# First attention of a two-layer kernel: four batches in flight, two pairs of score banks

### Which function is being tuned?

```python
def _L0_xattn_ref(query, key, value, Wq, bq, Wk, bk, Wv, bv, Wo, bo):
    Q = (query @ Wq.T + bq).reshape(B, S, H, Hd).transpose(0, 2, 1, 3)
    K = (key @ Wk.T + bk).reshape(B, S, H, Hd).transpose(0, 2, 1, 3)
    V = (value @ Wv.T + bv).reshape(B, S, H, Hd).transpose(0, 2, 1, 3)
    scores = jnp.einsum('bhqd,bhkd->bhqk', Q, K) * scale
    attn = jax.nn.softmax(scores, axis=-1)
    out = jnp.einsum('bhqk,bhkd->bhqd', attn, V)
    return out.transpose(0, 2, 1, 3).reshape(B, S, D) @ Wo.T + bo

x = x + tanh(g_xattn[0]) * _L0_xattn_ref(_layernorm(x), ctx_1024, ctx_1024, ...)
x = x + tanh(g_ffn[0])   * _L0_ffn_ref(_layernorm(x), ...)
x = x + tanh(g_xattn[1]) * _L1_xattn_ref(_layernorm(x), ctx_1024, ...)
x = x + tanh(g_ffn[1])   * _L1_ffn_ref(_layernorm(x), ...)
```

### Which lines change?

Batches n-3 to n+5 are in flight in a step; by-query scores use two banks (`a`), by-key scores two others (`b`), and Q/K stacks, probabilities, maxima and Q/K low parts get more buffers. The query stack's copy moves from VectorE to ScalarE. The context is laid out transposed by the host, so its transposition and its copies out of PSUM go, and GpSimd splits it into two f16 parts. Some of TensorE's waits are left out where an earlier wait of the same queue implies them. GpSimd splits the second layer's weights over steps 8 to 27, one piece a step as before.

```diff
-    sp.dma_start(k.ctx_sb[:, some, :], A["ctx_1024"][some].rearrange("b t d -> t b d")).then_inc(landed, 16)
+    sp.dma_start(k.ctx_sb[:, some, :], A["ctx_1024"][:, some]).then_inc(landed, 16)
...
+    DEEP = 4
+    FIRST, LAST = -5, B + 3
+    LOOP = (1, 7)
...
+        def every_step(engine, step):
+            for n in range(FIRST, DEEP * LOOP[0]):
+                step(n, n, lambda ahead, n=n: 0 <= n + ahead < B)
+            with engine.Fori(*LOOP) as i:
+                for s in range(DEEP):
+                    step(DEEP * i + s, DEEP * LOOP[0] + s, lambda ahead: True)
+            for n in range(DEEP * LOOP[1], LAST):
+                step(n, n, lambda ahead, n=n: 0 <= n + ahead < B)
...
             @block.vector
-                    nc.vector.tensor_tensor(row(k.cT_lo, n), front_bank[:, P:2 * P], row(k.cT_hi, n), ALU.subtract).then_inc(T_lo_ready, 1)
-                    nc.vector.tensor_copy(stack[:, w, 0].rearrange("p j n -> p (j n)"), stack_bank[:, :]).then_inc(stack_q, 1)
+                def step(n, s, live):
+                        transposed_lo(n + 3)
+                        add_to_x(n - 3)
+                        maxima(n + 1, s + 1, 0)
+                        maxima_out(n)
+                        maxima(n + 1, s + 1, 1)
+                        divide(n - 2)
+                        maxima(n + 1, s + 1, 2)
+                        values(n, s, live(3))
+                        projected_lo(n + 3, s + 3)
+                        maxima(n + 1, s + 1, 3)
+                        heads_transposed(n - 2)
+                        statistics(n + 5, s + 5)
...
             @block.gpsimd
-                    nc.gpsimd.tensor_copy(xn[:, w, 1, :], row(k.ctx_sb, n)).then_inc(xn_ready, 1)
+                    nc.gpsimd.tensor_copy(row(k.cT_hi, b), row(k.ctx_sb, b)).then_inc(cT_hi_ready, 1)
+                    pool.wait_ge(cT_hi_ready, b + 1)
+                    nc.gpsimd.tensor_tensor(row(k.cT_lo, b), row(k.ctx_sb, b), row(k.cT_hi, b), ALU.subtract).then_inc(cT_ready, 1)
...
             @block.scalar
-                    nc.scalar.activation(row(k.cT_hi, n), front_bank[:, P:2 * P], ACT.Copy).then_inc(T_hi_ready, 1)
+                def step(n, s, live):
+                        for r in (2, 3):
+                            exponentials(n - 1, s - 1, r)
+                        stacked(n + 2, s + 2, 0, q_stacked, stack_q)
+                        projected_hi(n + 3, s + 3)
+                        for r in (0, 1):
+                            exponentials(n, s, r)
+                        stacked(n + 2, s + 2, 1, k_stacked, stack_k)
+                        sums_out(n - 1)
+                        transposed_hi(n + 4)
...
             @block.tensor
-                    pe.wait_ge(stack_k, n + 1)
-                    pe.wait_ge(exp_done, R * n + some[-1] + 1)
+                    if unit == 0:
+                        pe.wait_ge(stack_k, n + 1)
+                    if s >= 1 or unit:
+                        pe.wait_ge(max_ready, R * n + 2 * unit)
...
                 def score_by_key(n, s, unit):
                     if unit == 0:
                         pe.wait_ge(maxT_ready, n + 1)
+                    pe.wait_ge(exp_done, R * n + R + 2 * unit)
...
+                def step(n, s, live):
+                        score_by_query(n + 1, s + 1, 0)
+                        score_by_key(n - 1, s - 1, 1)
+                        transpose_maxima(n, s, live(1))
+                        transpose_sums(n - 2)
+                        project_values(n, s, live(3))
+                        stack_up(n + 2, s + 2, 0, q_stacked)
+                        project(n + 3, live(0))
+                        score_by_query(n + 1, s + 1, 1)
+                        score_by_key(n, s, 0)
+                        stack_up(n + 2, s + 2, 1, k_stacked)
+                        transpose_heads(n - 2, s - 2, live(0))
+                        weigh(n - 1, s - 1, live(0))
+                        transpose(n + 4, s + 4)
+                        project_heads(n - 2)
...
+    laid_out = {"ctx_1024": lambda a: a.transpose(2, 0, 1),
```

More of the change, by code:

```diff
@@ L41 @@
 SPLIT = 2 * E * I1 + 2 * H * HD1
-SPLIT_FROM = 6
-SPLIT_STEP = SPLIT // (2 * (PAIRS - SPLIT_FROM))
+SPLIT_FROM, SPLIT_TO = 8, 28
+SPLIT_STEP = SPLIT // (SPLIT_TO - SPLIT_FROM)
 ROW = P + 4
@@ L452, in first_attention @@
         T_lo = sb("T_lo", [P, P], F16)
-        qk_hi = sb("qk_hi", [P, 2, P], F16)
-        qk_lo = sb("qk_lo", [P, 2, P], F16)
-        stack = sb("stack", [P, 2, 2, 4, P], F16)
+        qk_hi = sb("qk_hi", [P, 2, 2, P], F16)
+        qk_lo = sb("qk_lo", [P, 2, 2, P], F16)
+        stack = sb("stack", [P, DEEP, 2, 4, P], F16)
         V = sb("V", [P, 2, H, G])
-        neg_max = k.norms.xn[:, 1, 0, 0, :]
+        neg_max = k.norms.xn[:, 1, 0]
         neg_maxT = sb("neg_maxT", [P, P], BF16)
-        probs = k.downT[:, 0:2].rearrange("p c e n -> p (c e n)").rearrange("p (r n) -> p r n", r=R)
+        probs = (k.downT[:, 0:2].rearrange("p c e n -> p (c e n)").rearrange("p (r n) -> p r n", r=R),
+                 k.M[:, :, :, :].rearrange("p a h n -> p (a h n)").bitcast(F32).rearrange("p (r n) -> p r n", r=R))
@@ L461, in first_attention @@
         sums = k.downT[:, 2].rearrange("p e n -> p (e n)")[:, 0:4 * P]
         inv = sb("inv", [P, H])
-        heads_out = sb("heads_out", [P, P])
-        headsT = sb("headsT", [P, P])
-        score_bank = [ctx.enter_context(nc.psum_tensor(f"l0_score{n}", [P, 512], F32)) for n in range(R)]
+        heads_out, headsT = (k.norms.xn[:, 0, w, 1, :] for w in range(2))
+        a_bank, b_bank = ([ctx.enter_context(nc.psum_tensor(f"l0_{name}{n}", [P, 512], F32)) for n in range(2)] for name in ("a", "b"))
@@ L494, in _ @@
                 nc.vector.memset(work[:, :, 3:4], EPS).then_inc(primed, 1)
+                nc.vector.memset(neg_max[:, :, :], 0.0).then_inc(primed, 1)
+                nc.vector.memset(V[:, :, :, :], 1.0).then_inc(primed, 1)
                 dve.wait_ge(k.x_landed, FIRST_LOADS)
-                dve.wait_ge(primed, 4)
-                def statistics(n, w):
-                    nc.vector.bn_stats(bn[:, w, :], row(k.x_sb, n)).then_inc(bn_done, 1)
+                nc.vector.tensor_scalar(bias_row[:, :], k.bo[:, 0, :], k.tg[:, 0:1], None, ALU.mult).then_inc(primed, 1)
@@ L500, in statistics @@
+                dve.wait_ge(primed, 7)
+                def statistics(n, s):
+                    if s == B // LOADS:
+                        dve.wait_ge(tokens_landed, TOKEN_LOADS)
+                    if s >= 2:
+                        dve.wait_ge(xn_ready, n - 1)
+                    nc.vector.bn_stats(bn[:, s % 2, :], row(k.x_sb, n)).then_inc(bn_done, 1)
                     alone(nc, dve, carrier, bn_done, n + 1)
-                    nc.vector.bn_aggr(stats[:, w, :], bn[:, w, :]).then_inc(stats_ready, 1)
+                    nc.vector.bn_aggr(stats[:, s % 2, :], bn[:, s % 2, :]).then_inc(stats_ready, 1)
@@ L549, in add_to_x @@
                     dve.wait_ge(bias_added, n + 1)
[L550 to L592, removed]
@@ L615, in _ @@
[L615 to L623, removed]
+                pool.wait_ge(primed, 7)
+                def step(n, s, live):
+                    if not live(5):
+                        return
+                    b, w = n + 5, (s + 5) % 2
+                    pool.wait_ge(stats_ready, b + 1)
+                    if s + 5 >= 2:
+                        pool.wait_ge(T_moved, b - 1)
+                    normalise(nc, pool, stats[:, w, :], row(k.x_sb, b), xn[:, w, 0, :], work[:, w, :], norm_step, 3 * b).then_inc(xn_ready, 1)
+                    nc.gpsimd.tensor_copy(row(k.cT_hi, b), row(k.ctx_sb, b)).then_inc(cT_hi_ready, 1)
+                    pool.wait_ge(cT_hi_ready, b + 1)
+                    nc.gpsimd.tensor_tensor(row(k.cT_lo, b), row(k.ctx_sb, b), row(k.cT_hi, b), ALU.subtract).then_inc(cT_ready, 1)
+                    pool.wait_ge(xn_ready, b + 1)
+                    nc.gpsimd.tensor_tensor(taker[:, 1:2], taker[:, 0:1], taker[:, 0:1], ALU.add)
+                    nc.gpsimd.tensor_tensor(row(k.x_sb, b), row(k.x_sb, b), bias_row[:, :], ALU.add).then_inc(bias_added, 1)
@@ L630, in split @@
                     nc.gpsimd.tensor_tensor(k.w_lo[:, some], k.w_raw[:, some], k.w_hi[:, some], ALU.subtract)
+                for n in range(FIRST, SPLIT_FROM):
+                    step(n, n, lambda ahead, n=n: 0 <= n + ahead < B)
                 pool.wait_ge(k.split_landed, 16 * 4)
[L633 to L636, removed]
+                with pool.Fori(SPLIT_FROM // DEEP, SPLIT_TO // DEEP) as i:
+                    for s in range(DEEP):
+                        step(DEEP * i + s, DEEP + s, lambda ahead: True)
+                        split(DEEP * i + s - SPLIT_FROM)
             @block.scalar
@@ L665, in sums_out @@
                     nc.scalar.activation(sums[:, :], sum_bank[:, :], ACT.Copy).then_inc(sums_ready, 1)
-                def step(n, w, first=False):
-                    if not first:
```

(176 more changed lines are left out.)

109 lines of the change are left out of this document (43 added, 66 removed).

### What did one profiled run look like?

One profiled execution on the slowest core, in us unless ns is written; L12 is line 12 of the kernel. 1 busy time (PEld: TensorE's weight loads), 2 busy tenths in 40 slices (PEclk: granted clock), 3 DMA queues, 4 the chain that ended last, 5 costly groups with the idle time before them and its releaser, 6 DMA issues. The chain is left out here.

```text
span 902.5 us, 32327 instructions
## 1 busy us (share of the span) xinstructions
PE 824.4 (91%) x10784; PEld 660.3 (73%) x10787; DVE 693.4 (77%) x2654; ACT 537.4 (60%) x1136; POOL 482.6 (53%) x914
## 2 busy tenths in 40 slices
PE   4888888888858999699999999999999999979996
PEld 2666666666647888488888888888888888546774
DVE  5688887888868999377877878878778778647775
ACT  1456555565533555577777777777777777324443
POOL 6233344455522222546666667666676666416665
PEclk9699999999988999899999999999999999999998
DMA  8999980000001000000000000000000000023200
GB/s 227 344 216 249 234 184 0 0 0 0 0 3 62 1 0 0 2 2 4 5 6 6 6 6 6 6 6 6 6 3 3 6 6 6 12 47 77 64 28 16
DMA packets 65452, 41.82 MB, mean 46 GB/s; under 512 B 8857, under 2 KB 61475, under 8 KB 65168
## 3 DMA queue, kind: packets, MB, share of 16 engines
q1 hardware_dynamic: 63152, 37.20, 16.7%
q0 software_dynamic: 2272, 4.27, 1.4%
HBM read 18.47 MB, written 23.44 MB: 46 GB/s over the span
## 5 line engine op out<-in xcount | busy, mean ns | idle before, releaser
L1563 PE MATMUL l_pv<-l_Z,l_probs 128*128 128x129 f32 x1024 | 164.1, 284 | 0.5 <-DVE l_acc L1141 0.5
L1563 PEld LDWEIGHTS l_pv<-l_Z,l_probs 128*128 128x128 f32 x1024 | 138.4, 191 | 20.0 <-DVE l_acc L1141 7.4
L1367 POOL TENSOR_TENSOR l_qk_lo<-w,l_qk_hi 128x512 f16<-128x512 f32 x132 | 148.9, 1159 | 4.1 <-ACT l_qk_hi L1421 4.1
L413 POOL TENSOR_TENSOR l_work<-l_stats,l_work 128x1 f32<-128x1 f32 x69 | 13.1, 190 | 202.6 <-DVE l_stats L501 124.8
L1141 DVE SCALAR_TENSOR_TENSOR x_sb<-l_pv,l_inv,x_sb 128x128 f32 (+1 forms) x256 | 89.8, 351 | 35.3 <-DVE l_inv L1128 6.9
L51 PE MATMUL l_tz<-M,cT 128*128 128x512 f16 x396 | 108.7, 384 | 0.3 <-ACT l_Z L1432 0.3
L1417 ACT ACTIVATE w<-l_qk_bank 128x512 f32<-128x512 f32 x133 | 79.4, 597 | 47.4 <-PE l_qk_bank L51 45.7
L1427 ACT ACTIVATE l_probs<-l_b 128x512 f32<-128x512 f32 x128 | 72.8, 595 | 51.5 <-PE l_b L1529 51.5
L661 ACT ACTIVATE downT<-l_score 128x512 f32<-128x512 f32 x128 | 72.7, 598 | 41.5 <-PE l_score L758 41.5
L1118 DVE TENSOR_REDUCE l_neg_max<-l_a 128x4 f32<-128x512 f32 x132 | 84.6, 682 | 11.5 <-PE l_a L1507 11.0
L526 DVE TENSOR_REDUCE n_xn<-l_score 128x4 f32<-128x512 f32 x132 | 87.2, 682 | 8.0 <-PE l_score L735 8.0
(11 more groups left out here) (268 smaller groups left out, 2347.4 us busy)
## 6 DMA issues: line engine op xcount, KB each, us to landing
expert_rows<-empty_row SPq DMA_DIRECT2D x8, 2178.0 KB, 24.2
f_rows<-expert_rows SPq DMA_DIRECT2D x45, 66.0 KB
x_sb<-in_x SPq DMA_DIRECT2D x4, 512.0 KB, 6.5
ctx_sb<-in_ctx SPq DMA_DIRECT2D x4, 512.0 KB, 6.4
w<-in_L_ffn_w SPq DMA_DIRECT2D x1, 2048.0 KB, 10.6
w_raw<-in_L_ffn_gate_w SPq DMA_DIRECT2D x1, 1408.0 KB, 7.9
w_raw<-in_L_ffn_up_w SPq DMA_DIRECT2D x1, 1408.0 KB, 10.0
downT<-in_L_ffn_down_w SPq DMA_DIRECT2D x2, 512.0 KB, 4.2
```

Source lines behind the costliest of these rows:

```text
L1367: nc.gpsimd.tensor_tensor(qk_lo[:, w, m, Q * u:Q * u + Q].rearrange("p t n -> p (t n)"), qk[:, u, m, :], qk_hi[:, w, m, Q * u:Q * u + Q].r ...
L1563: last = nc.tensor.matmul(pv_bank[m % 2][:, h * (P + 1):(h + 1) * (P + 1)], probs[:, 2 * m + h, :], Z[:, w, 2 * m + h, :], start=True, sto ...
```

### What were the times without the change?

| | before |
|---|---|
| median of 3 runs | 906.76 us |
| profiled execution, its own time | 904.25 us |
| its span | 902.5 us |
| PE, DVE, ACT, POOL busy over the span | 91%, 77%, 60%, 53% |

### Faster or slower?

Change in run time: -5.6%.

| | before | after |
|---|---|---|
| median of 8 runs | 905.56 us (903.82 to 907.04) | 855.60 us (853.37 to 856.23) |
| profiled execution, its own time | 904.25 us | 855.84 us |
| its span | 902.5 us | 854.1 us |
| copy of the transposed maxima, batch 0 | 27.24 us | 28.61 us |
| the same, batch 31 | 249.15 us | 197.76 us |

The ratio of the times is 0.9444, 95% interval 0.9429 to 0.9459: 50 us faster. The step is read from the starts of the copy of the transposed maxima, one a batch, in the timelines. Before they lie 6.92 and 7.00 us apart by turns, after 5.38 us three times and 5.68 us once, at the end of the loop's body of four steps. The first attention ends 50.9 us earlier; the stages behind it are 2.5 us longer in this pair of profiled executions.

What follows compares the result with a forecast made beforehand. It took a ring of waits round one batch's four score banks to bound the first attention: 32 steps x (6.81 - 5.4) = 45 us saved, less 5 for fill and drain, about 40, so 867 us, range 850 to 888.

Steps and rivals of the forecast that it cites:

- a ring round the four score banks: First attention: waits round one batch's four score banks bound the 6.81 us step; own bank pairs for each pass should remove them.
- The wait of 31.9 us in total for the exponentials: First attention: TensorE's weight loads at L735 held by the exponentials, 31.9 us, the visible piece of the ring, should go.
- The step: First attention: each of 32 steps falls from 6.81 to 5.4 us, saving 45 us.
- The loads behind the 5.4: First attention, busy time a step after the change: VectorE about 4.7 us, ScalarE 4.3, GpSimd 4.1.
- The 5.2 us for TensorE: First attention: TensorE's need a step, estimated at about 5.2 us because its 6.08 us holds overlapping modelled ends.
- Fill and drain: Ends of the first attention: the deeper pipeline fills over five short steps and drains over three, charged at 5 us.
- The other side: First attention: two-bank hand-overs close a ring anew, the step stays at 6.8 us, about 915 us; slower was given 0.06.

### Why was the prediction right in the time, and wrong in a reason?

**Main cause.** The old step was set by a ring, that is, by a chain of waits that leads from an operation on one batch over several engines to the same operation on the next, and not by the work of one engine. The new order sets the links of this ring further apart, so that TensorE no longer waits for the exponentials (1.14 us a step before, 30.7 us in 27 steps). It takes the step from 6.96 to 5.455 us. With the new order and VectorE's old work the kernel took 873.61 us against 906.50 before; with the old order and VectorE relieved it took 905.67; with both, 855.60. So the order, with the deeper buffers that it needs, brings 33 us, and VectorE's relief 18 more, but only behind the new order. Order and buffers were not tried apart.

**The ring of the old order**, in the timeline of the kernel before (start, us, engine, line, what was waited for):

```profile
205.76 0.33 PE L744 MATMUL l_misc<-ident,n_xn 128*128 128x128 f32 x1
...
206.12 0.29 DVE L531 CAST l_neg_maxT<-l_misc 128x128 bf16<-128x128 f32 x1 [0.42 <-PE l_misc L744]
...
206.47 0.40 PE L753 MATMUL l_score<-l_neg_maxT,n_xn 32*128 32x128 bf16 x8
...
207.13 0.60 ACT L661 ACTIVATE downT<-l_score 128x512 f32<-128x512 f32 x1 [1.15 <-PE l_score L758]
...
207.85 0.60 ACT L657 ACTIVATE l_stack<-l_stack_bank 128x512 f16<-128x512 f32 x1
...
208.34 0.59 ACT L661 ACTIVATE downT<-l_score 128x512 f32<-128x512 f32 x1
...
208.98 0.22 PEld L735 LDWEIGHTS l_score<-l_stack 32*128 32x128 f16 x8 [0.26 <-ACT downT L661]
208.99 0.40 PE L735 MATMUL l_score<-l_stack 32*128 32x128 f16 x8
...
209.43 0.69 DVE L526 TENSOR_REDUCE n_xn<-l_score 128x4 f32<-128x512 f32 x1 [0.18 <-PE l_score L735]
...
210.03 0.60 DVE L511 SCALAR_TENSOR_TENSOR l_qk_lo<-l_front,bias,l_qk_hi 128x128 f16<-128x128 f32 x2
...
210.49 0.40 PE L735 MATMUL l_score<-l_stack 32*128 32x128 f16 x8 [0.69 <-ACT downT L661]
...
210.55 0.68 DVE L526 TENSOR_REDUCE n_xn<-l_score 128x4 f32<-128x512 f32 x1
...
211.15 0.28 DVE L550 TENSOR_TENSOR x_sb<-l_misc,x_sb 128x128 f32 x1
...
211.35 1.28 DVE L526 TENSOR_REDUCE n_xn<-l_score 128x4 f32<-128x512 f32 x2
```

Transposed maxima (L744), their copy, scores by key, two exponentials with the key stack's copy between, scores by query (L735), and then VectorE's unbroken row of the four maxima with two other operations, from 209.43 to 212.63 us: there the next transposition starts, one step later. The query stack's copy and the context's low part, which the change takes from VectorE, stand outside this row, between 206.33 and 207.40 us. A second ring, through the third and the fourth exponential to the second scores by query (the wait of 0.69 us) and the weighing, was only some 0.2 us shorter: a copy of 0.42 us put into it lengthened the step by 0.20, the same copy in ScalarE's idle time did nothing, and taking an addition of 0.20 us out of the first ring brought 0.095 us a step; then VectorE no longer came last, and TensorE's row behind the exponentials did.

**In the new order** TensorE takes the scores of one batch between the scores of another, and weighs what was exponentiated earlier:

```profile
150.24 1.09 ACT L652 ACTIVATE M<-l_b 128x512 f32<-128x512 f32 x2 [0.64 <-PE l_b L750]
...
151.82 0.23 PE L727 MATMUL l_a<-l_stack 32*128 32x128 f16 x2
...
152.26 0.69 DVE L541 TENSOR_REDUCE n_xn<-l_a 128x4 f32<-128x512 f32 x1 [0.26 <-PE l_a L727]
...
153.07 1.08 PE L761 MATMUL l_sum_bank<-M,l_V 128*32 128x128 f32 x32
...
153.59 0.68 DVE L541 TENSOR_REDUCE n_xn<-l_a 128x4 f32<-128x512 f32 x1
...
154.18 0.28 DVE L560 COPY n_xn<-l_misc 128x128 f32<-128x128 f32 x1
...
154.52 0.30 PEld L779 LDWEIGHTS l_misc<-wo,n_xn 128*128 128x128 f32 x2 [0.30 <-DVE n_xn L560]
...
154.94 0.23 PE L727 MATMUL l_a<-l_stack 32*128 32x128 f16 x2
...
155.56 0.33 PE L736 MATMUL l_misc<-ident,n_xn 128*128 128x128 f32 x1
```

The weighing (L761, 153.07 us) reads exponentials that ended at 151.33 us, and an extra copy between exponentials no longer changes the steady step. The fourth maximum (L541) ends at 154.27 us and is used in the next step, 1.29 us later (L736). TensorE is busy for 98% of the step and its longest wait for another engine is short: the heads' copy (L560) stands behind the maxima and releases the output projection (L779) after 0.30 us. Which of the two sets the new step was not tried.

**The reason that was wrong.** The prediction laid the old step to a ring round the four score banks, broken by giving each pass its own pair. The ring through maxima and exponentials was there, and maxima that are ready ahead of their use are a part of the order that brought the gain. Banks of their own for the two passes are not: the new order with all four banks shared by both passes took 856.06 us. The wait of 31.9 us in total for the exponentials, on which the prediction rested, stood for the larger part (0.88 us a step, at the second scores by query) in the ring that was 0.2 us shorter. The other 0.26 us stood at the first scores by query, in the ring that bound. There a bank's hand-over was a link, but a small one: VectorE was held back by it for 0.18 us a step. From this row I estimate that two pairs of banks in the old order would have saved no more than about 0.2 of 6.96 us; that kernel was not run. The Trainium skill, in "Perfetto Trace Analysis", section "Optimization Strategy", says that the same gap repeating on an engine that should be saturated can mean too little SBUF or PSUM for the next tile. For PSUM the measurement differs: with the new order the gaps went without a bank's change. For SBUF it is open, since every run of the new order has the deeper buffers.

**The step** was sized well: 5.4 us foretold, 5.455 measured. That of before was read as 6.81 us from a count of maxima in a window of 80 us, whose edges cut steps; the starts of one operation give 6.96. 31 steps x 1.505 us make 46.7 us, against the 45 foretold for 32. The loads behind the 5.4 were nearly right: VectorE 4.7 us a step foretold and 5.0 measured, ScalarE 4.3 and 4.5, GpSimd 4.1 and 4.1. The 5.2 us for TensorE, which made the 5.4, were an estimate from no row; its matmuls are busy for 5.3 us, and in that there was some luck.

**Fill and drain** were the term that failed. The prediction charged 5 us for the deeper pipeline; measured, all that isn't the steady step gave 4.2 us back. The first copy of transposed maxima comes 1.4 us later than before and the tail behind the last is 0.5 us longer. But between the first and the last batch the old kernel lost 6.1 us to irregular steps and the new one, on balance, none. Before, the second batch came 10.37 us after the first, at a granted clock of 0.50 from 25 to 35 us (the lower level, 1.2 GHz), after a stretch from 15 to 20 us in which TensorE was busy 2.66 of 5 us; and two steps of 8.25 and 8.19 us lie where the clock is below full. After, the clock is 1.00 in all of that, although TensorE was busy only 2.83 us from 15 to 20 us. Two rows of each kernel, before and then after (stretch, its length, busy us of PE, PEld, DVE, ACT and POOL, then the granted clock, DMA share, GB/s):

```profile
15.00:20.00 5.00, 2.66 (x26) 1.75 (x24) 1.29 (x5) 1.39 (x6) 4.46 (x15) 1.00 1.15 318
...
25.00:30.00 5.00, 3.83 (x41) 2.88 (x41) 3.69 (x11) 1.09 (x4) 0.06 (x1) 0.50 1.00 420
...
15.00:20.00 5.00, 2.83 (x15) 1.11 (x13) 1.01 (x4) 0.91 (x3) 4.05 (x13) 1.00 1.13 298
...
25.00:30.00 5.00, 3.40 (x64) 2.62 (x66) 3.98 (x13) 2.24 (x7) 3.06 (x11) 1.00 1.01 427
```

In the kernel after, the first batches follow each other in 4.6 to 5.5 us, where the back half of the step has nothing to do yet, and the last two in 4.75 and 4.45 us. Together that pays for two slow steps (7.84 and 6.48 us) at the loop's entry, where TensorE stood 2.3 and 1.3 us for nothing that the profile shows ("issue"). 46.7 + 6.1 - 1.4 - 0.5 = 50.9 us. Of the 10.9 us between the 40 foretold and these 50.9, 9.2 are this term; the stages behind took 2.5 us of them back in this pair of executions. So the likeliest time of 867 us was 11 us too long, and the range of 850 to 888 held. That the clock held is seen in the trace; why it held, and whether it does in every execution of the new order, was not tried (variants of the new order show 0.74 to 1.00 from 20 to 40 us, those of the old 0.57 to 0.74).

**The other side**, a ring closed anew by the hand-overs of the two banks, did not come: the waits for them (L541 for scores) are 0.3 us at most.

The Trainium skill, in "Perfetto Trace Analysis", section "Identifying the Most-Contended Engine", advises to optimize the engine with the highest occupancy first. In the old order that held no answer: VectorE was busy 5.76 of 6.96 us a step (83%; TensorE's weight loads, one of the two measures by which the page judges that engine, 69%), and taking 0.6 us of that away (to 5.18) changed nothing. In the new order it holds: VectorE's work put back costs 18 us.

### What carries over to other kernels?

When no engine fills a step, look for the ring: follow one batch from an operation to the same operation a step later, and note which operations stand on it; only those count, and a lighter engine beside the ring brings nothing. Setting dependent operations one step further apart, with the buffers that this takes, breaks such a ring, and the lighter load pays afterwards, so the two belong together. An operation moved within a ring must be checked against every wait of the next engine: here a second semaphore kept the addition in the ring.

### What did the runs show of the hardware?

A longer repeated wait cost more than it added to the steady step. A copy that raised TensorE's wait for the exponentials from 0.69 to 1.11 us lengthened the steady step by 0.20 us, 6 us in all, but the kernel by 12.6 us. The granted clock fell below full in five of ten stretches of 20 us, about every 40 us, and each time one step took 1.3 to 1.4 us more. With the same copy in ScalarE's idle time the wait stayed at 0.69 us and the clock fell in two of the ten, as in the kernel before. In the new order, with waits of 0.3 us, it did not fall in the steady loop.

In the first passes of the loop TensorE stood for 1.3 to 2.3 us at a time with "issue" as the only mark. In the kernel after, the clock stayed at 1.00 behind that. With eight waits more on TensorE, or one copy more on ScalarE, it was 0.66 from 55 to 60 us behind such a stand. Kernels whose steady steps differ by 0.045 us or less came out 4 to 6 us apart in this way, so a difference of that size between two variants is not yet the worth of the edit.
